# Joining two transposed 16-bit planes with one alternating ScalarE copy in an attention and expert kernel

## The chip, the cores and the metric

The kernel runs on one core of a Trainium2 chip. Its metric is the device time of one execution in microseconds, as the median of several runs. Lower is better.

## What is computed

A transformer layer in float32 on 2 x 512 tokens of width 512: layer norm, grouped-query attention with a sliding window of 64 (32 query heads, 8 key/value heads, head size 128), and a mixture of 8 experts of which each token takes the best 2. The sum of both is added to the input.

```python
def _L0_attn_ref(x, wq, wk, wv, wo):
    q = (x @ wq.T)...; k = (x @ wk.T)...; v = (x @ wv.T)...
    o = _gqa_swa_attention(q, k, v, 64)       # softmax(q k^T / sqrt(128), masked) v
    return o @ wo.T
def _L0_ffn_ref(x, W_gate, b_gate, W_e, b_e):
    logits = x @ W_gate + b_gate
    _, top_idx = jax.lax.top_k(logits, 2)
    y_all = jax.nn.relu(jnp.einsum('bsd,edh->bseh', x, W_e) + b_e)
    return jnp.take_along_axis(y_all, top_idx[..., None], axis=2).mean(axis=2)
xn = _layernorm(x)
x = x + _L0_attn_ref(xn, ...) + _L0_ffn_ref(xn, ...)
```

## The kernel before

**Stages.** A first stage of some 80 us normalises the 8 tiles of 128 tokens, makes the values of all heads and routes the tokens to experts (up to 23 tiles of 128 gathered rows). Then eight passes follow, one for each key/value head: passes 0 to 6 run the loop body `a_pass`, pass 7 is `last_pass`. A pass takes about 73 us. It holds the key and query products of two halves of the tokens (`item`), eight units of attention (scores, exponential, value product, output product; a unit is 128 tokens with four heads) and up to three expert tiles.

**Precision.** Products of float32 are made from two rounded halves, hi and lo, with three matmuls. ScalarE makes each hi half (L648 for weights), GpSimd or VectorE the lo half.

**Transposes by DMA.** In passes 0 to 6 two things are transposed by a DMA instead of TensorE: the attention weights of a unit, and the gathered rows of an expert tile. The DMA transposes 16-bit values only. So a float32 tile is cut into two planes, the low and the high 16 bits of each value; both are transposed in one DMA, and the planes have to be put together again. That is what the change touches:
- `p_joined(g, u)` on ScalarE waits for the transpose of unit u and for the value product of the unit before, and writes `pT`. Its two copies are L767 (low plane) and L769 (high plane, which signals `pt_out`). TensorE's `heads` (L1365, p_o <- pT, v) waits for `pt_out`, and so does SyncE before the transpose of a unit two further on. It runs 56 times, 8 in each of 7 passes.
- `rows_joined(g, c)` on ScalarE waits for the transpose of the gathered rows and writes `planes[1]` from `planes[0]`. Its copies are L747 and L749 (which signals `x_joined`). SyncE waits for `x_joined` ahead of the next transposed rows and two weight loads, GpSimd ahead of gathers, and ScalarE itself ahead of `rows_hi` (L755 to L759). It runs 23 times.

Each second copy waits for the first by a semaphore of ScalarE's own (`pt_low`, `x_low`). In both functions the first copy writes the even 16-bit places of the target and the second the odd ones; both read 512 values in a row.

**Order on ScalarE.** Each engine runs its instructions in order, and the order is written by hand in `a_step`. Around the joins of step s of a pass it is: at step 2 the join of unit 0 first, the exponential (L796), the hi half of unit 0's output (L774), the hi halves of the second expert weights, the join of unit 1 and the join of the second rows, then the expert output (L822). At step 3 come the exponential and the copy of the last query item into qT (L658), for which the scores of step 4 wait (L1405). At step 4 the hi halves of the third expert weights (`e2a`, `e2b`, L648, loaded from `in_we`) come last; step 5 begins with the join of unit 3, for which the value product of unit 3 waits.

Of the kernel before, what the change touches and what calls it, by code (L numbers as in the profile page):

```python
# [7 lines left out]
T = ROWS // P  # L8
TB = NTOK // P
KC = DM // P  # L10
# [12 lines left out]
MP = -(-MT // G)  # L23
# [78 lines left out]
def build(nc, x, wq, wkv, wo, wg, bg, we, be, out):  # L102
    fp32, f32r, bf16 = mybir.dt.float32, mybir.dt.float32r, mybir.dt.bfloat16
    u32, i32, u16 = mybir.dt.uint32, mybir.dt.int32, mybir.dt.uint16
# [12 lines left out]
    with ctx:  # L117
        def sb(name, shape, dt=fp32):
            return ctx.enter_context(nc.sbuf_tensor(name, shape, dt))
# [4 lines left out]
        def sem(name):  # L124
            return ctx.enter_context(nc.semaphore(name))
# [20 lines left out]
        pT = sb("pT", [P, 2, HG, W])  # L146
        p_planes = [sb(f"p_planes{i}", [P, 2, 2, 2 * P], u16) for i in range(2)]
        pT_planes = [sb(f"pT_planes{i}", [P, 2 * 4, P], u16) for i in range(2)]
# [4 lines left out]
        planes = [sb(f"planes{i}", [P, 2 * DM], u16) for i in range(2)]  # L153
        xgT_planes = planes[0][:, :].rearrange("p (a c) -> p a c", c=P)
# [87 lines left out]
        s_mm, s_read, s_max, s_top, s_sum = sem("s_mm"), sem("s_read"), sem("s_max"), sem("s_top"), sem("s_sum")  # L242
        p_exp, p_inv, p_norm = sem("p_exp"), sem("p_inv"), sem("p_norm")
        pt_mm, pt_out = sem("pt_mm"), sem("pt_out")
        p_split, pt_low = sem("p_split"), sem("pt_low")
        p_turned = [sem("p_turned0"), sem("p_turned1")]
        o_mm, o_hi, o_lo = sem("o_mm"), sem("o_hi"), sem("o_lo")
        out_mm, out_acc = sem("out_mm"), sem("out_acc")
        idx_done = sem("idx_done")
        xg_in = [sem("xg_in0"), sem("xg_in1")]  # L250
        xt_in, x_low, x_joined = sem("xt_in"), sem("x_low"), sem("x_joined")
        x_hi, x_kept, x_lo = sem("x_hi"), sem("x_kept"), sem("x_lo")
        y_mm, y_bias, y_relu = sem("y_mm"), sem("y_bias"), sem("y_relu")
        y_added = sem("y_added")
# [26 lines left out]
        def unit(g, u):  # L281
            return FREE + g * T + u
# [343 lines left out]
        def _(act):  # L626
# [116 lines left out]
            def rows_joined(g, c, last):  # L743

                act.wait_ge(xt_in, g * (16 * MP) + 16 * (c + 1))
                joined = planes[1][:, :].rearrange("p (a c h) -> p a c h", a=KC, h=2)
                nc.scalar.copy(joined[:, :, :, 0], xgT_planes[:, 0:KC, :]).then_inc(x_low, 1)  # L747
                act.wait_ge(x_low, g * MP + c + 1)
                nc.scalar.copy(joined[:, :, :, 1], xgT_planes[:, KC:2 * KC, :]).then_inc(x_joined, 1)  # L749

            def rows_hi(g, c):

# [8 lines left out]
            def p_joined(g, u):  # L761

                b = u % 2
                act.wait_ge(p_turned[b], P_FREE + g * (8 * T) + 16 * (u // 2 + 1))
                act.wait_ge(o_mm, unit(g, u))
                joined = pT[:, :, :, :].rearrange("p j h q -> p (j h q)").bitcast(u16).rearrange("p (a c h) -> p a c h", a=4, h=2)
                nc.scalar.copy(joined[:, :, :, 0], pT_planes[b][:, 0:4, :]).then_inc(pt_low, 1)  # L767
                act.wait_ge(pt_low, g * T + u + 1)
                nc.scalar.copy(joined[:, :, :, 1], pT_planes[b][:, 4:8, :]).then_inc(pt_out, 1)  # L769

            def heads_hi(g, u):

# [4 lines left out]
            def a_step(g, s, joining):  # L777
# [6 lines left out]
                if joining and s == 1:  # L784
                    rows_joined(g, 0, last)
                    rows_hi(g, 0)
                if s != 3 and 2 <= s <= T + 1:
                    p_joined(g, s - 2)
# [18 lines left out]
                if s == 2:  # L807
                    heads_hi(g, 0)
                    act.wait_ge(y_mm, tile(g, 1))
                    for name in ("e1a", "e1b"):  # L810
                        hi(name, arrived(g, name, last))
                    p_joined(g, 1)
                if tile_at(JOIN_STEP, s, last) is not None:
                    rows_joined(g, JOIN_STEP[s], last)
# [17 lines left out]
                if s == T + 1:  # L832
                    rows_joined(g + 1, 0, False)
# [671 lines left out]
```

## Time and profile before

| | |
|---|---|
| median of 3 runs | 656.6 us (656.39 to 660.66) |
| the profiled execution | 662.7 us, span 660.6 us |
| TensorE matmul busy | 644.4 us (98%) |
| TensorE weight load busy | 539.3 us (82%) |
| VectorE busy | 377.3 us (57%) |
| ScalarE busy | 382.9 us (58%) |
| GpSimd busy | 300.4 us (45%) |
| mean granted TensorE clock | 0.994 |

The span is the time from the first to the last instruction of the profiled execution. Busy time of matmuls counts their pipelined overlap, so consecutive matmuls of 0.39 us start 0.23 us apart. An idle time is put down to what ended last before it.

### The profile page before, as it was taken

What the parts mean: (1) busy time and instruction counts of PE and PEld (TensorE: products, weight loads), DVE (VectorE), ACT (ScalarE), POOL (GpSimd) and SP (SyncE); (2) the same over time, 40 slices, a digit from 0 to 9 for tenths busy, and PEclk for the clock granted to TensorE, in tenths of its full rate; (3) what the DMA queues carried; (4) which work ended last, traced back from release to release, by engine and by line L of the source; (5) the groups of instructions that cost most, each with busy time, mean ns of one, the idle gap of its engine ahead of it and who ended that gap; (6) DMA issues with size and microseconds to landing.
All of it is one profiled execution on the core that took longest, in us unless ns stands there. A gap on an engine that the chain in (4) does not pass through costs nothing.

```text
span 660.6 us, 9846 instructions
## 1 busy us (share of the span) xinstructions
PE 644.4 (98%) x3164; PEld 539.3 (82%) x3164; DVE 377.3 (57%) x774; ACT 382.9 (58%) x638; POOL 300.4 (45%) x279
## 2 busy tenths in 40 slices
PE   8999999899999999999999999999999999999997
PEld 8888887688888887788878888788888887788885
DVE  6623168543777267743877278744876286732553
ACT  4661277644775466834774367745774377646752
POOL 3272167420954165621854067423863086424533
PEclk9999999799999999999999999999999999999999
DMA  8554859545795469645885569535985569534444
GB/s 295 200 208 177 224 147 206 128 86 173 167 230 109 115 177 207 158 85 173 199 198 111 134 185 234 123 65 188 233 181 107 169 147 240 109 74 158 101 118 153
DMA packets 129860, 107.23 MB, mean 162 GB/s; under 512 B 88241, under 2 KB 103601, under 8 KB 129841
## 3 DMA queue, kind: packets, MB, share of 16 engines
q1 hardware_dynamic: 124064, 92.58, 52.3%
q0 software_dynamic: 5776, 14.42, 11.0%
q8 instruction: 9, 0.15, 0.1%
q14 instruction: 11, 0.08, 0.0%
HBM read 69.23 MB, written 17.04 MB: 131 GB/s over the span
## 4 chain that ended last, share of the span: by engine, by line
PE 61%; issue 12%; DMA 7%; DVE 7%; ACT 6%; POOL 5%; SPq 2%; POOLq 0%; ACTq 0%; DVEq 0%
PE p_item L1210 21%; PE p_out L1348 11%; PE p_item L1255 6%; DMA stage<-in_we 5%; PE p_out L1354 5%; PE p_o L1365 5%; PE p_scores L1405 3%; PE p_y L1210 3%; DMA pT_planes<-p_planes 2%; POOL w_e_lo L511 2%; PE p_scores L1441 1%; DVE p_planes L1126 1%; ACT pT L767 1%; PE p_item L1271 1%; ACT ring L796 1%
## 5 line engine op out<-in xcount | busy, mean ns | idle before, releaser
L511 POOL TENSOR_TENSOR w_e_lo<-stage,w_e_hi 128x1024 fp32r<-128x1024 f32 x46 | 110.3, 2434 | 158.9 <-ACT w_e_hi L648 158.9
L1210 PE MATMUL p_item<-xT_hi,w_q_hi 128*128 128x512 f32 x256 | 108.0, 422 | 0.0
L1210 PE MATMUL p_item<-xT_hi,w_q_lo 128*128 128x512 f32 x256 | 100.8, 394 | 0.0
L1210 PE MATMUL p_item<-xT_lo,w_q_hi 128*128 128x512 f32 x256 | 100.3, 392 | 0.0
L1348 PE MATMUL p_out<-w_o_hi,oT_hi 128*128 128x512 f32 x252 | 99.2, 394 | 0.2
L1348 PE MATMUL p_out<-w_o_lo,oT_hi 128*128 128x512 f32 x252 | 98.2, 390 | 0.0
L1063 DVE TENSOR_TENSOR acc<-p_out,acc 128x512 f32<-128x512 f32 x63 | 43.2, 686 | 87.5 <-PE p_out L1354 87.5
L1365 PE MATMUL p_o<-pT,v 128*128 128x256 f32 x256 | 67.3, 385 | 5.9 <-ACT pT L769 5.9
L1354 PE MATMUL p_out<-w_o_hi,oT_lo 128*128 128x512 f32 x252 | 67.6, 390 | 0.0
L517 POOL TENSOR_TENSOR carry<-iota_e 128x1 f32<-128x1 f32 x69 | 17.6, 255 | 108.8 <-ACT y L822 61.9
L1405 PEld LDWEIGHTS p_scores<-kT,qT 128*128 128x128 f32 x448 | 59.0, 194 | 8.7 <-issue 5.1
L796 ACT ACTIVATE ring<-ring 128x384 f32<-128x384 f32 x56 | 29.3, 523 | 61.4 <-DVE ring L1109 61.4
L1405 PE MATMUL p_scores<-kT,qT 128*128 128x96 f32 x448 | 58.8, 275 | 3.5 <-ACT qT L658 3.5
L1365 PEld LDWEIGHTS p_o<-pT,v 128*128 128x128 f32 x256 | 48.1, 190 | 17.1 <-ACT pT L769 8.3
L774 ACT CAST oT_hi<-p_o 128x512 fp32r<-128x512 f32 x56 | 32.8, 585 | 49.7 <-PE p_o L1365 49.7
L1116 DVE TENSOR_REDUCE rsum<-ring 128x4 f32<-128x384 f32 x56 | 31.0, 553 | 51.2 <-ACT ring L796 51.2
L1126 DVE COPY p_planes<-p_pt 128x384 uint16<-128x384 uint16 x112 | 57.2, 552 | 4.4
L1083 DVE TENSOR_TENSOR oT_lo<-p_o,oT_hi 128x512 fp32r<-128x512 f32 x64 | 44.0, 687 | 25.9 <-ACT oT_hi L774 20.1
L1210 PEld LDWEIGHTS p_item<-xT_hi,w_q_lo 128*128 128x128 f32 x256 | 48.3, 189 | 11.3
L1348 PEld LDWEIGHTS p_out<-w_o_hi,oT_hi 128*128 128x128 f32 x252 | 47.3, 188 | 12.3 <-DVE acc L1063 2.7
L1210 PEld LDWEIGHTS p_item<-xT_lo,w_q_hi 128*128 128x128 f32 x256 | 48.6, 190 | 9.4
L1210 PEld LDWEIGHTS p_item<-xT_hi,w_q_hi 128*128 128x128 f32 x256 | 48.6, 190 | 9.0
(202 smaller groups left out, 1315.6 us busy)
## 6 DMA issues: line engine op xcount, KB each, us to landing
stage<-in_we SPq DMA_DIRECT2D x46, 512.0 KB, 4.5
stage<-in_wq SPq DMA_DIRECT2D x16, 512.0 KB, 5.8
stage<-in_wo SPq DMA_DIRECT2D x16, 512.0 KB, 7.7
be_b<-in_be SPq DMA_DIRECT2D x23, 256.0 KB, 3.7
v_rows<-qT SPq DMA_DIRECT2D x16, 256.0 KB, 2.1
v<-v_rows SPq DMA_DIRECT2D x16, 256.0 KB, 3.5
y_rows<-y POOLq DMA_DIRECT2D x3, 768.0 KB, 6.2
acc<-in_x SPq DMA_DIRECT2D x8, 256.0 KB, 9.0
```

The lines of the kernel that those rows point to most:

```text
L511: nc.gpsimd.tensor_tensor(lo_ap, staged(name), F(hi_ap), ALU.subtract).then_inc(w_split, 1)
L774: nc.scalar.copy(oT[0][:, :, :].rearrange("p h (c q) -> p c h q", c=4), p_o[:, :].rearrange("p (c h q) -> p c h q", c=4, h=HG)).then_inc(o ...
L796: nc.scalar.activation(pr[:, s % 2, :, :], pr[:, s % 2, :, :], ACT.Exp).then_inc(p_exp, 1)
L1063: nc.vector.tensor_tensor(acc[:, u, :], src[:, :], acc[:, u, :], ALU.add).then_inc(out_acc, 1)
L1083: nc.vector.tensor_tensor(oT[1][:, :, :].rearrange("p h (c q) -> p c h q", c=4), p_o[:, :].rearrange("p (c h q) -> p c h q", c=4, h=HG), F ...
L1126: nc.vector.tensor_copy(p_planes[s % 2][:, :, :, at:at + KW], parts[:, i, :, :, :]).then_inc(p_split, 1)
L1210: ins = nc.tensor.matmul(out_ap, a, b, start=(n == 1), stop=(n == 3 * len(terms)))
L1255: ins = nc.tensor.matmul(p_item[n % 2][:, cols], a, b, start=(k + i == 0), stop=(k + 1 == KC and i == 2), skip_group_check=True)
L1348: nc.tensor.matmul(output_bank(u, last)[:, :], oT[0][:, h, :], w_o[n][:, h, :], start=(h + n == 0), stop=False)
L1354: ins = nc.tensor.matmul(output_bank(u, last)[:, :], oT[1][:, h, :], w_o[0][:, h, :], start=False, stop=(h == HG - 1))
L1365: ins = nc.tensor.matmul(p_o[:, jj * 256:(jj + 1) * 256], v[:, b, t, jj, :], pT[:, jj, :, :], start=True, stop=True)
L1405: ins = nc.tensor.matmul(p_rows[:, c, 0:KW], qT[:, b, 4 * t + c, :, :], kT[:, b, keys], start=True, stop=True, skip_group_check=True)
```

## The change

In both functions the two copies of 512 values become one copy of 1024. It writes the target in order, and its read pattern takes a value of the low plane, then the value at the same place of the high plane, 512 values (1024 bytes) further on, and so on. The semaphores `pt_low` and `x_low` and the waits on them are gone. `pt_out` and `x_joined` are signalled by the one copy. Nothing else differs.

```diff
             def rows_joined(g, c, last):
 
                 act.wait_ge(xt_in, g * (16 * MP) + 16 * (c + 1))
-                joined = planes[1][:, :].rearrange("p (a c h) -> p a c h", a=KC, h=2)
-                nc.scalar.copy(joined[:, :, :, 0], xgT_planes[:, 0:KC, :]).then_inc(x_low, 1)
-                act.wait_ge(x_low, g * MP + c + 1)
-                nc.scalar.copy(joined[:, :, :, 1], xgT_planes[:, KC:2 * KC, :]).then_inc(x_joined, 1)
+                nc.scalar.copy(planes[1][:, :].rearrange("p (a c h) -> p a c h", a=KC, h=2),
+                               xgT_planes[:, :, :].rearrange("p (h a) c -> p a c h", h=2)).then_inc(x_joined, 1)
...
                 act.wait_ge(o_mm, unit(g, u))
-                joined = pT[:, :, :, :].rearrange("p j h q -> p (j h q)").bitcast(u16).rearrange("p (a c h) -> p a c h", a=4, h=2)
-                nc.scalar.copy(joined[:, :, :, 0], pT_planes[b][:, 0:4, :]).then_inc(pt_low, 1)
-                act.wait_ge(pt_low, g * T + u + 1)
-                nc.scalar.copy(joined[:, :, :, 1], pT_planes[b][:, 4:8, :]).then_inc(pt_out, 1)
+                nc.scalar.copy(pT[:, :, :, :].rearrange("p j h q -> p (j h q)").bitcast(u16).rearrange("p (a c h) -> p a c h", a=4, h=2),
+                               pT_planes[b][:, :, :].rearrange("p (h a) c -> p a c h", h=2)).then_inc(pt_out, 1)
```

## Rows read from the trace of the kernel before

**Rows 1.** The page's first part: busy us, share of span, instructions, by engine.

```profile
PE 644.4 (98%) x3164; PEld 539.3 (82%) x3164; DVE 377.3 (57%) x774; ACT 382.9 (58%) x638; POOL 300.4 (45%) x279
```

**Rows 2.** Waits of TensorE: who waited for whom, total us, times, longest us.

```profile
PE p_o L1365 <- ACT pT L769: 5.9, 6, 2.9
PE p_scores L1405 <- ACT qT L658: 3.5, 3, 1.4
```

**Rows 3.** ScalarE's groups by line and shape: busy us, mean ns | idle before.

```profile
L648 ACT CAST w_e_hi<-stage 128x1024 fp32r<-128x1024 f32 x46 | 47.4, 1049 | 5.8 <-DMA stage<-in_we 5.6
L767 ACT COPY pT<-pT_planes 128x512 uint16<-128x512 uint16 x56 | 43.7, 781 | 3.1 <-DMA pT_planes<-p_planes 3.0
L769 ACT COPY pT<-pT_planes 128x512 uint16<-128x512 uint16 x56 | 43.6, 778 | 1.8
...
L747 ACT COPY planes<-planes 128x512 uint16<-128x512 uint16 x23 | 17.7, 772 | 0.0
...
L680 ACT COPY planes<-ring 128x512 uint16<-128x512 uint16 x16 | 9.1, 630 | 0.0
...
L755 ACT CAST xgT_hi<-planes 128x512 fp32r<-128x512 f32 x8 | 5.1, 632 | 0.0
```

**Rows 4.** TensorE's timeline, the nine waits: start, length, instruction [idle before, releaser].

```profile
94.57 1.13 PE L1365 MATMUL p_o<-pT,v 128*128 128x256 f32 x4 [0.38 <-ACT pT L769]
...
103.92 1.13 PE L1405 MATMUL p_scores<-kT,qT 128*128 128x96 f32 x8 [0.91 <-ACT qT L658]
...
120.69 1.65 PE L1365 MATMUL p_o<-pT,v 128*128 128x256 f32 x3 [2.91 <-ACT pT L769]
...
255.49 1.13 PE L1405 MATMUL p_scores<-kT,qT 128*128 128x96 f32 x8 [1.40 <-ACT qT L658]
...
269.85 1.13 PE L1365 MATMUL p_o<-pT,v 128*128 128x256 f32 x4 [0.47 <-ACT pT L769]
...
342.80 1.13 PE L1365 MATMUL p_o<-pT,v 128*128 128x256 f32 x4 [0.63 <-ACT pT L769]
...
415.96 1.13 PE L1365 MATMUL p_o<-pT,v 128*128 128x256 f32 x4 [0.81 <-ACT pT L769]
...
548.19 1.13 PE L1405 MATMUL p_scores<-kT,qT 128*128 128x96 f32 x8 [1.14 <-ACT qT L658]
...
562.78 1.13 PE L1365 MATMUL p_o<-pT,v 128*128 128x256 f32 x4 [0.70 <-ACT pT L769]
```

**Rows 5.** ScalarE's timeline ahead of the wait at 342.80 (pass 3, unit 3).

```profile
340.24 1.05 ACT L648 CAST w_e_hi<-stage 128x1024 fp32r<-128x1024 f32 x1 [0.16 <-DMA stage<-in_we]
341.19 0.76 ACT L767 COPY pT<-pT_planes 128x512 uint16<-128x512 uint16 x1
341.99 0.76 ACT L769 COPY pT<-pT_planes 128x512 uint16<-128x512 uint16 x1
```

**Rows 6.** ScalarE's timeline in pass 1, steps 2 and 3.

```profile
177.02 0.80 ACT L767 COPY pT<-pT_planes 128x512 uint16<-128x512 uint16 x1
177.85 0.79 ACT L769 COPY pT<-pT_planes 128x512 uint16<-128x512 uint16 x1
178.50 0.77 ACT L747 COPY planes<-planes 128x512 uint16<-128x512 uint16 x1
179.31 0.78 ACT L749 COPY planes<-planes 128x512 uint16<-128x512 uint16 x1
179.95 0.59 ACT L822 ACTIVATE y<-p_y 128x512 f32<-128x512 f32 x1
...
180.85 0.58 ACT L658 COPY qT<-p_item 128x512 f32<-128x512 f32 x1
```

**Rows 7.** TensorE's timeline in pass 1, value product of unit 1, then step 4's scores.

```profile
180.82 1.02 PE L1365 MATMUL p_o<-pT,v 128*128 128x256 f32 x4
181.68 1.03 PE L1405 MATMUL p_scores<-kT,qT 128*128 128x96 f32 x8
```

**Rows 8.** Stretches: us, busy us (instructions) of PE, PEld, DVE, ACT, POOL, granted clock, DMA share, GB/s.

```profile
120.00:127.00 7.00, 6.32 (x20) 5.39 (x21) 5.14 (x10) 5.99 (x10) 3.59 (x5) 0.53 0.36 59
127.00:160.00 33.00, 33.00 (x152) 27.48 (x151) 13.61 (x25) 13.19 (x21) 6.11 (x8) 1.00 0.46 112
```

More of the change, by code:

```diff
@@ L244, in build @@
         pt_mm, pt_out = sem("pt_mm"), sem("pt_out")
-        p_split, pt_low = sem("p_split"), sem("pt_low")
+        p_split = sem("p_split")
         p_turned = [sem("p_turned0"), sem("p_turned1")]
@@ L250, in build @@
         xg_in = [sem("xg_in0"), sem("xg_in1")]
-        xt_in, x_low, x_joined = sem("xt_in"), sem("x_low"), sem("x_joined")
+        xt_in, x_joined = sem("xt_in"), sem("x_joined")
         x_hi, x_kept, x_lo = sem("x_hi"), sem("x_kept"), sem("x_lo")
```

## The prediction

> **What bounds the kernel now.** I read the page first. TensorE is busy for 644.4 of 660.6 us, ScalarE for 382.9 [rows 1], so time can only be won where TensorE waits. The view of waits, cut to TensorE, is therefore the second one. Only two of its lines point at ScalarE behind a join of planes: 5.9 us in six waits of the value product p_o for the second copy into pT (L769), and 3.5 us in three waits of the score product for the qT copy (L658) [rows 2]. That is 9.4 us in all, and it is the whole prize. The third view, TensorE's timeline, gives each wait its place [rows 4]. Six stand ahead of p_o: 0.38, 2.91, 0.47, 0.63, 0.81 and 0.70 us (the third to sixth ahead of unit 3 of passes 2, 3, 4 and 6; the 2.91 is unit 3 of pass 0, the 0.38 its unit 0). Three stand ahead of the scores of step 4: 0.91, 1.40 and 1.14 us, in passes 0, 2 and 6. The fourth view, ScalarE's timeline, shows what precedes such a wait, and its groups by line and shape [rows 3] give the price of each copy.
>
> **What is removed and added.** 56 pairs into pT (781 and 778 ns) and 23 pairs into planes[1] (about the same) become 79 single copies of 1024 16-bit values [rows 3]. One wait on ScalarE's own semaphore goes with each pair. A pair holds ScalarE's queue from its first start to the start of what follows: 177.02 to 178.50 is 1.48 us for pT, 178.50 to 179.95 is 1.45 us for planes [rows 6]. Its result is ready 1.56 us after the start (341.19 to 341.99 + 0.76) [rows 5].
>
> **Price of the new copy.** No row shows a copy of 1024 16-bit values, nor one whose read jumps 1024 bytes between neighbours. Near rows bound it [rows 3]:
> - Count: 1024 elements of 32 bits take 1049 ns, 512 take 632, so an element costs (1049 - 632)/512 = 0.81 ns and the fixed part is about 215 ns. L680 reads 16-bit values two apart and writes 512 of them contiguously in 630 ns: neither 16-bit width nor that read costs anything or gains anything. If the jumping read is also free, the copy takes 1.05 us. That is the lower end.
> - Today's joins read contiguously and write every second 16-bit value, and take 781, which is 150 ns more than L680. The new write is contiguous, as in L680, so this surcharge should go. If it stayed per element, 1024 values would take 215 + 1024 x (781 - 215)/512 = 1.35 us. That is the middle.
> - If every read that changes plane costs a second element time, it is 215 + 1024 x 1.62 = 1.87 us. That is the upper end; nothing in the trace supports it, and nothing excludes it.
>
> I take 1.05 us, because L680 is the nearest row: it too reads apart and writes in order, and runs at the plain rate. A rule about reads is weighed against that choice here. The Trainium skill (SBUF — State Buffer, Specifications) says that the memory has lines of 16 bytes and that full speed needs at least two hits on a line. Read strictly, the change makes every access a new line, and that speaks for the slow end. L680 doesn't test it, since four of its reads fall in 16 bytes. The skill's measurement on VectorE (Vector Engine (DVE) Microarchitecture Reference, Measured stream behaviour on trn2) has two sides: 1.73 ns against 1.054 per column where one source hops at every element, but the full rate where a single read stream alternates between two regions. The second is this change's pattern, though on another engine; no row here shows either. An estimate by that page's ratio of 1.64 is 215 + 1024 x 0.81 x 1.64 = 1.58 us, and the kernel's time would then stand still.
>
> **What of it lies on the path.** With 1.05 us the queue is held for 0.95 us (the wide casts start about 0.1 us before their predecessor ends: 340.24, 1.05 long, is followed at 341.19 [rows 5]). ScalarE saves (1.48 + 1.45)/2 - 0.95 = 0.52 us per pair, 79 x 0.52 = 41 us in all. Most of that lies beneath TensorE's work and is worth nothing.
> - Ahead of p_o of unit 3: the last half of the third expert weights arrives, L648 casts it, then comes the pair, then the product [rows 5]. The DMA decides when this begins, so only the pair's length to ready counts: 1.56 - 1.05 = 0.51 us. Four of the six waits are longer than that. The two of 0.38 and 0.47 us hold it nearly, since a wait costs about 0.11 us more than its idle time: a p_o group is 1.13 us long after a wait [rows 4] and 1.02 without one [rows 7]. 6 x 0.51 = 3.1 us.
> - Ahead of the scores of step 4: ScalarE runs without a break through a pair for pT, a pair for planes, the expert's output, the exponential and then the qT copy that the scores need [rows 6]. Two pairs: 2.93 - 2 x 0.95 = 1.03 us. All three waits hold it (the 0.91 with those 0.11): 3 x 1.03 = 3.1 us.
> - In the other passes the scores are not waited for, but only just: in pass 1 the qT copy ends at 180.85 + 0.58 = 181.43 and the scores start at 181.68 [rows 6, 7]. Nothing is won there, and it is where a slower copy would be paid.
> - SyncE queues the next transposes and weight loads behind pt_out and x_joined, and GpSimd its gathers behind x_joined. Both come sooner; neither is a wait of TensorE in these rows, so nothing is added.
>
> The sum is 3.1 + 3.1 = 6.2 us. The profiled execution took 662.7 us (span 660.6) and would take 656.5. It is itself 6.1 us above the median of 656.6, so I subtract the 6.2 from the median: 650.4 us. What stands next in each place is TensorE's own work; the long wait of pass 0 keeps 2.4 us, and that is a weight load, which the change doesn't touch.
>
> **The rivals.**
> - Slower, by the read. A join of 1.87 us holds the queue 1.77 us, 0.30 more than now, and is ready 0.31 us later. The scores of step 4 have next to no slack in any pass, so seven passes pay 2 x 0.30 less about 0.05: 3.9 us. p_o of unit 3 waits in five passes, and the other two are counted as on the brink, which no row here shows: 7 x 0.31 = 2.2; unit 0 of pass 0 adds 0.3. That is +6.4 us: 663.0. For it: the read has no precedent in the trace. Against it: L680. It decides from a copy of about 1.56 us upward, which is break-even both for the queue and for the ready time.
> - Slower still: if a jump costs two more element times (2.7 us a copy, 1.14 more on the queue than now), the same places give 7 x 2.3 + 7 x 1.14 = 24 us: 681.
> - Middle: the copy takes 1.35 us, a pair saves 0.22 on the queue and 0.21 to ready. 6 x 0.21 + 3 x 0.43 = 2.6 us: 654.0, within what can be told from no change. The saving may also be in full and be swallowed, if the weight loads arrive no sooner and the scores then wait for the late transpose: that too ends between 652 and 656.
> - More is won, by the clock. Behind the 2.91 us wait of pass 0 the granted clock is 0.53 for seven microseconds, against 1.00 in the stretch after [rows 8]. That is close to 1.2 instead of 2.4 GHz. The 6.32 us of matmuls there are 6.32 x 0.53 = 3.35 us at full clock, so the dip costs 3.0 us. Waits of up to 1.40 us have no dip behind them [rows 4]; if the wait of 2.4 us that is left has none either, the time is 647.4. Against it: the wait shrinks by a sixth only, and the median's executions may not have the dip at all.
> - The change doesn't do what it says: the copy could be issued as two instructions. Then the own-semaphore wait alone goes, 0.03 us a pair (177.85 against 177.02 + 0.80 [rows 6]), and the time stays at 656.
>
> **How the numbers follow.** Full rate as summed 0.50 (650.4, alone 647.5 to 653); full rate with the clock 0.08 (647.4); middle, swallowed or not done 0.16 (652 to 656); slow read 0.22 (663.0); slower still 0.04. The likeliest gives the prediction, 650.4. The range reaches from 646.5 to 663.5: it leaves out the last case, the upper half of the slow read and a little beneath. About 1% is what a measurement here tells from no change: 650.0 and 663.2. Half of the first case falls below 650.0, with the clock's case that is 0.33 faster. Half of the slow read and what is worse is above 663.2: 0.16 slower. The rest, 0.51, is within 1%.
>
> **What would show it.** The new L746 and L764 rows at 1.05 us with 56 and 23 instances, and ScalarE's busy time down by 40 us, show the price; 1.35 or 1.6 to 1.9 us names the rival. TensorE's waits for pT should be down to some 2.8 us, nearly all in pass 0, and those for qT under 0.4 us. The prediction is wrong if the copies are short and these waits remain (then a DMA ends them), if the clock row of 120 to 127 us changes, or if a new wait of TensorE for another engine appears.

## The result and the profile after

| | before | after |
|---|---|---|
| median of 17 runs | 656.85 us | 651.75 us |
| lowest to highest | 656.03 to 664.1 | 650.35 to 655.91 |
| ratio, 95% interval | | 0.9911 [0.9893, 0.9930] |
| profiled execution (span) | 662.7 (660.6) us | 650.93 (648.8) us |

The change makes the kernel 0.9% faster: 5.1 us by the medians, 5.8 us by the ratio. That is clear of the noise, and within the 1% that I called "same". The prediction was 650.4 us, 6.2 us less than before.

ScalarE's groups of the changed kernel (line, copy, count | busy us, mean ns | idle before) answer to [rows 3]:

```profile
L764 ACT COPY pT<-pT_planes 128x1024 uint16<-128x1024 uint16 x56 | 65.7, 1173 | 1.0 <-DMA pT_planes<-p_planes 0.9
L648 ACT CAST w_e_hi<-stage 128x1024 fp32r<-128x1024 f32 x46 | 47.4, 1048 | 6.2 <-DMA stage<-in_we 6.1
...
L746 ACT COPY planes<-planes 128x1024 uint16<-128x1024 uint16 x23 | 26.9, 1170 | 0.0
```

The join is one instruction of 1.17 us where the two took 781 and 778 ns. It is 0.12 us more than a wide cast of as many elements. The waits of TensorE answer to [rows 2]:

```profile
PE p_o L1361 <- ACT pT L764: 2.6, 3, 1.7
...
PE p_scores L1401 <- ACT qT L658: 0.7, 1, 0.7
```

9.4 us of waits in nine places became 3.3 us in four. TensorE's timeline places them, as [rows 4] did (start, length, instruction [idle before, releaser]):

```profile
103.73 1.13 PE L1401 MATMUL p_scores<-kT,qT 128*128 128x96 f32 x8 [0.70 <-ACT qT L658]
...
119.33 1.13 PE L1361 MATMUL p_o<-pT,v 128*128 128x256 f32 x4 [1.70 <-ACT pT L764]
...
407.46 1.13 PE L1361 MATMUL p_o<-pT,v 128*128 128x256 f32 x4 [0.68 <-ACT pT L764]
...
479.68 1.13 PE L1361 MATMUL p_o<-pT,v 128*128 128x256 f32 x4 [0.22 <-ACT pT L764]
```

The 0.22 us stands in pass 5, where before there was none. The wait of pass 0 fell from 2.91 to 1.70 us, 1.2 us, of which a join that is ready 0.39 us sooner is only a third. ScalarE's timeline shows the rest: the second half of the third expert weights began its cast at 117.18 us, against 118.14 before, though SyncE issued its loads at nearly the same time in both.

```profile
117.18 1.05 ACT L648 CAST w_e_hi<-stage 128x1024 fp32r<-128x1024 f32 x1 [0.15 <-DMA stage<-in_we]
118.13 1.15 ACT L764 COPY pT<-pT_planes 128x1024 uint16<-128x1024 uint16 x1
```

This wait also scatters with the execution: it is 3.0 us in pT_only and 1.5 us in queue_held and in slow_join. Two of the three waits for qT that went, those of passes 2 and 6, have such a cause as well. ScalarE was idle for 1.63 and 1.38 us ahead of the join of unit 1 there, until the transpose had landed. Its timeline of before, in pass 2:

```profile
250.99 0.79 ACT L767 COPY pT<-pT_planes 128x512 uint16<-128x512 uint16 x1 [1.63 <-DMA pT_planes<-p_planes]
```

In pass 1, ScalarE's timeline answers to [rows 6]. The two joins hold the queue for 2.16 us (173.01 to 175.17) where the two pairs held it 2.93 us:

```profile
173.01 1.18 ACT L764 COPY pT<-pT_planes 128x1024 uint16<-128x1024 uint16 x1
174.09 1.17 ACT L746 COPY planes<-planes 128x1024 uint16<-128x1024 uint16 x1
175.17 0.59 ACT L818 ACTIVATE y<-p_y 128x512 f32<-128x512 f32 x1
```

The stretch of [rows 8] (us, busy us of PE, PEld, DVE, ACT, POOL, granted clock, DMA share, GB/s) has no clock dip in this execution, though the prediction wanted this row unchanged:

```profile
120.00:127.00 7.00, 7.00 (x37) 5.91 (x36) 5.95 (x12) 4.92 (x8) 5.29 (x6) 1.00 0.56 131
```

So the two profiled spans differ by more than the kernels do: 11.8 us against 5.1 in the medians. Of it 6.1 us are the waits above and about 3.0 the dip of before. The remaining 2.7 us are not assigned in full, but part of them lies at a place that the prediction did not look at. The waits above are those of TensorE's matmuls. Its weight loads (PEld) have one more in the kernel before, that of the output product for VectorE's sum into acc, and it is gone in the changed kernel:

```profile
PEld p_out L1348 <- DVE acc L1063: 2.7, 6, 0.5
```

One small wait is new, 0.4 us for VectorE's ring (L1260) in the first stage.

### The profile page after: what moved, and what is told of

It is laid out like the page before. It is cut to its first block, busy times and chain, and to the rows that moved or that the text cites. A ratio compares the mean times of both kernels' runs of the same rounds, so it can differ in the third digit from the quotient of the medians.

```text
span 648.8 us, 9761 instructions
## 1 busy us (share of the span) xinstructions
PE 638.5 (98%) x3164; PEld 537.7 (83%) x3164; DVE 377.1 (58%) x774; ACT 355.4 (55%) x559; POOL 300.1 (46%) x279
## 3 DMA queue, kind: packets, MB, share of 16 engines
q0 software_dynamic: 5776, 14.42, 10.7%
## 4 chain that ended last, share of the span: by engine, by line
PE 60%; issue 17%; POOL 7%; DMA 6%; DVE 6%; ACT 2%; SPq 1%; POOLq 0%; ACTq 0%; DVEq 0%
PE p_item L1206 20%; PE p_out L1344 11%; PE p_out L1350 6%; PE p_o L1361 6%; PE p_item L1251 4%; DMA stage<-in_we 4%; PE p_scores L1401 4%; PE p_y L1206 4%; POOL w_e_lo L511 3%; DMA stage<-in_wkv 1%; POOL w_o_lo L511 1%; PE p_y L1374 1%; PE p_scores L1437 1%; POOL ring L580 1%; DMA pT_planes<-p_planes 1%
## 5 line engine op out<-in xcount | busy, mean ns | idle before, releaser
L1361 PE MATMUL p_o<-pT,v 128*128 128x256 f32 x256 | 66.0, 380 | 2.6 <-ACT pT L764 2.6
L764 ACT COPY pT<-pT_planes 128x1024 uint16<-128x1024 uint16 x56 | 65.7, 1173 | 1.0 <-DMA pT_planes<-p_planes 0.9
L658 ACT COPY qT<-p_item 128x512 f32<-128x512 f32 x64 | 37.3, 582 | 34.3 <-PE p_item L1206 34.0
```

The costliest lines, as they stand in the source:

```text
L658: nc.scalar.copy(qT[:, b, :, n, :], src[:, :].rearrange("p (j q) -> p j q", j=NQ)).then_inc(item_out, 1)
L764: nc.scalar.copy(pT[:, :, :, :].rearrange("p j h q -> p (j h q)").bitcast(u16).rearrange("p (a c h) -> p a c h", a=4, h=2), pT_planes[b][: ...
L1361: ins = nc.tensor.matmul(p_o[:, jj * 256:(jj + 1) * 256], v[:, b, t, jj, :], pT[:, jj, :, :], start=True, stop=True)
```

## The experiments

Each join is described by two times, both read from timelines: *ready*, from its first start to the end of its last copy, and *held*, from its first start to the start of what follows on ScalarE.

**Again, beside three variants.** The changed kernel itself, measured anew.

> The changed kernel itself, beside the three that follow. The measured copies last 1.17 us, so a pair holds ScalarE's queue 1.07 us in place of 1.46 and its result is ready after 1.17 in place of 1.56 us: 0.39 us less in both. By the waits of the kernel before, 6 x 0.39 + 3 x 0.78 = 4.7 us less than before, 0.7%. A rival holds that the gain is the clock dip of pass 0, seen in the profiled execution of before alone: then the ratio should scatter with it and the other parts of this call should show nothing of their own.

0.9900 [0.9879, 0.9921], 652.6 against 658.85 us. The gain holds: 6.6 us by the ratio. Its profile did have a clock dip, behind a wait of TensorE for pT of 1.83 us in pass 0, seen in the stretches:

```profile
115.00:120.00 5.00, 3.45 (x16) 2.51 (x14) 2.27 (x4) 3.21 (x4) 3.51 (x3) 1.00 1.11 206
120.00:125.00 5.00, 4.72 (x19) 4.04 (x20) 3.94 (x8) 4.86 (x8) 2.35 (x5) 0.69 0.35 63
```

So the dip comes and goes with the execution, on the changed kernel too. The gain does not hang on it: of the runs beside one another here, those with a mean granted clock of 0.999 or 1.000 have a median of 657.7 us before (14 runs) and of 652.0 us with the change (4 runs). Whether the shorter wait makes the dip rarer is open; it stood behind 2.91 and 1.83 us, and not behind 1.70.

**One half of the change at a time.**

```diff
 pT_only:   p_joined    one copy;  rows_joined two copies as before
 rows_only: rows_joined one copy;  p_joined    two copies as before
```

> Only the joins into pT are single copies; the gathered rows keep two. Theory of the waits: 6 x 0.39 (ahead of the value product) + 3 x 0.39 (one of the two pairs ahead of the step 4 scores) = 3.5 us less than before, ratio 0.9947. Rival, that the gain comes from the queues of SyncE and GpSimd that x_joined opens: about 0. ScalarE's busy time should fall by 56 x 0.386 = 22 us.

> Only the joins of gathered rows are single copies. Theory of the waits: 3 x 0.39 = 1.2 us less than before, ratio 0.998. Rival, that x_joined releases what matters: most of the 5 us of the whole change, ratio 0.993. ScalarE's busy time should fall by 23 x 0.375 = 8.6 us.

pT_only: 0.9968 [0.9951, 0.9986]. rows_only: 0.9966 [0.9944, 0.9988]. Both halves gain about 0.3%. Neither is nothing, and rows_only is far from the whole change, so x_joined's release is not the main cause. The split was not the expected one: pT_only falls just short of its 0.9947 and rows_only does somewhat better than 0.998, which is inside its interval. The 23 joins of rows are worth as much as the 56 of pT within the intervals, so their number is not what counts. A place where both count is shown below, at queue_held.

**The same copy the other way round.** One copy of 1024 that reads in order and writes spaced.

```diff
-nc.scalar.copy(planes[1][:, :].rearrange("p (a c h) -> p a c h", a=KC, h=2),
-               xgT_planes[:, :, :].rearrange("p (h a) c -> p a c h", h=2))
+nc.scalar.copy(planes[1][:, :].rearrange("p (n h) -> p h n", h=2),
+               planes[0][:, :].rearrange("p (h n) -> p h n", h=2))
```

> One copy of 1024 values as in the change, but in the other order: it reads the planes one after the other and writes every second 16-bit place, first the even ones, then the odd ones, as the two copies before did. If the surcharge of a spaced 16-bit write (150 ns per 512) is per element, the copy lasts 1.35 us and 6 x 0.21 + 3 x 0.43 = 2.6 us are won, ratio 0.996. If it is per instruction, it lasts 1.20 us and the time is that of the change, ratio 0.993. That also tells whether the alternating read is what costs the 0.12 us above the 1.05 of a wide copy.

```profile
L764 ACT COPY pT<-pT_planes 128x1024 uint16<-128x1024 uint16 x56 | 76.5, 1366 | 1.1 <-DMA pT_planes<-p_planes 1.1
```

1.37 us a copy, and 0.9956 [0.9940, 0.9972]. The surcharge of the spaced write is per element, and the order of the loops inside the one copy decides about half of the gain.

**Forms of a copy by themselves.** 24 copies behind the stored output.

> The changed kernel, with 24 extra copies on ScalarE after all output is stored, eight forms three times, each 16-bit to 16-bit in the on-chip memory: in order to in order (1024), the change's alternating read (1024), contiguous read with spaced write (1024), alternating read of 512 and of 2048, a read that goes round eight places 256 bytes apart, a read of every eighth value (16 bytes apart), and a spaced read with in-order write (2 x 512). The time of the kernel grows by the extra copies and means nothing. If a jump of the read costs a fixed part, 512, 1024 and 2048 all lie the same 0.12 us above 0.63, 1.05 and 1.87; if it is per element, they lie 0.06, 0.12 and 0.25 above. If every access of a new place costs another element time, the eight-place and the 16-byte reads take 1.9 us; if only two places in turn are served at the full rate, the alternating read is near 1.1 and those two near 1.9.

The last form was described wrongly there: it reads in order and writes alternately to two places 1024 bytes apart. All three repeats of each form agree to the nanosecond. From ScalarE's timeline, in the order of the list (the 6.58 us stand behind the store of the output):

```profile
653.00 1.04 ACT L897 COPY stage<-acc 128x1024 uint16<-128x1024 uint16 x1 [6.58 <-DMA out<-acc]
...
654.07 1.16 ACT L897 COPY stage<-acc 128x1024 uint16<-128x1024 uint16 x1
...
655.26 1.33 ACT L897 COPY stage<-acc 128x1024 uint16<-128x1024 uint16 x1
...
656.62 0.67 ACT L897 COPY stage<-acc 128x512 uint16<-128x512 uint16 x1
...
657.33 2.12 ACT L897 COPY stage<-acc 128x2048 uint16<-128x2048 uint16 x1
...
659.48 1.91 ACT L897 COPY stage<-acc 128x1024 uint16<-128x1024 uint16 x1
...
661.42 1.99 ACT L897 COPY stage<-acc 128x1024 uint16<-128x1024 uint16 x1
...
663.44 4.70 ACT L897 COPY stage<-acc 128x1024 uint16<-128x1024 uint16 x1
```

| form | us | above in order |
|---|---|---|
| 1024, in order to in order | 1.04 | |
| 1024, read alternates between two places | 1.16 | 0.12 |
| 1024, spaced write | 1.33 | 0.29 |
| 512, alternating read | 0.67 | about 0.05 |
| 2048, alternating read | 2.12 | about 0.24 |
| 1024, read goes round eight places | 1.91 | 0.87 |
| 1024, read 16 bytes apart | 1.99 | 0.95 |
| 1024, write alternates between two places | 4.70 | 3.66 |

(The in-order time of 512 and 2048 values is not among the forms; it is taken as 1.04 us less or more by 0.81 ns an element, the slope of the wide and narrow casts.) The alternating read costs per element, but only about 0.1 ns. Eight places in turn, or a step of 16 bytes, cost a whole further element time of 0.85 to 0.93 ns. The rule of the Trainium skill (SBUF — State Buffer, Specifications), that each crossing to a new line pays, agrees with eight places and with the step of 16 bytes; for two places in turn the measurement differs from a strict reading of it, and the measurement decides. The Trainium skill (Vector Engine (DVE) Microarchitecture Reference, Measured stream behaviour on trn2) states an exception for VectorE: a single read stream that alternated between two regions ran at the full read rate. ScalarE comes near it here, with 1.16 us against 1.04 in order. The same alternation on the side of the write is the costliest form by far.

**Ready sooner, but the queue held as long.** The changed kernel with a copy of 340 spare values behind each join.

```diff
 nc.scalar.copy(pT..., pT_planes[b]...).then_inc(pt_out, 1)
+nc.scalar.copy(spare[:, 1, :], spare[:, 0, :]).then_inc(spare_p, 1)
```

> The changed kernel, with a copy of 340 spare float32 values on ScalarE behind each join, so that the result is ready after 1.17 us as in the change but the queue is held for about 1.5 us as before. Theory of two terms: the ready term of 6 x 0.39 = 2.3 us stays, the queue term of 3 x 0.78 = 2.3 us goes: ratio about 0.9965 to before. If the queue were all that mattered, 1.000; if the ready time were, 0.992.

0.9994 [0.9973, 1.0015]: nothing that can be told from noise is left of the gain. ScalarE's timeline shows a join ready after 1.18 us and the queue held 1.45 us, as before the change (174.18 to 175.63):

```profile
174.18 1.18 ACT L771 COPY pT<-pT_planes 128x1024 uint16<-128x1024 uint16 x1
175.26 0.48 ACT L775 COPY spare<-spare 128x340 f32<-128x340 f32 x1
175.63 1.17 ACT L750 COPY planes<-planes 128x1024 uint16<-128x1024 uint16 x1
```

My theory of two terms that add up had 0.9965, which lies outside the interval. TensorE's waits (us, times, longest; the last line is of its weight loads) show what takes the place of the old ones:

```profile
PE p_o L1371 <- ACT pT L771: 3.0, 5, 1.5
PE p_out L1354 <- DVE acc L1069: 2.0, 7, 0.3
PE p_scores L1411 <- ACT qT L661: 0.9, 1, 0.9
...
PEld p_out L1354 <- DVE acc L1069: 5.0, 7, 0.7
```

The wait of the output product for VectorE's sum into acc is not new: it is the one that the weight loads of before had for 2.7 us in six passes, now grown. The timelines of pass 2 show where it comes from: the last cast of the third expert weights, the value product behind it, and the output product after that. First before (its value product, at 269.85, is in [rows 4]), then queue_held, then the changed kernel (pass 1):

```profile
267.28 1.05 ACT L648 CAST w_e_hi<-stage 128x1024 fp32r<-128x1024 f32 x1 [0.23 <-DMA stage<-in_we]
274.67 0.50 PE L1348 MATMUL p_out<-w_o_hi,oT_hi 128*128 128x512 f32 x1
...
263.51 1.05 ACT L651 CAST w_e_hi<-stage 128x1024 fp32r<-128x1024 f32 x1 [0.18 <-DMA stage<-in_we]
265.69 1.13 PE L1371 MATMUL p_o<-pT,v 128*128 128x256 f32 x4
269.42 0.69 DVE L1078 TENSOR_TENSOR xgT_lo<-p_y,xgT_hi 128x512 fp32r<-128x512 f32 x1 [0.53 <-ACT xgT_hi L764]
270.03 0.68 DVE L1069 TENSOR_TENSOR acc<-p_out,acc 128x512 f32<-128x512 f32 x1
270.77 0.50 PE L1354 MATMUL p_out<-w_o_hi,oT_hi 128*128 128x512 f32 x1 [0.31 <-DVE acc L1069]
...
189.16 1.05 ACT L648 CAST w_e_hi<-stage 128x1024 fp32r<-128x1024 f32 x1 [0.17 <-DMA stage<-in_we]
191.34 1.13 PE L1361 MATMUL p_o<-pT,v 128*128 128x256 f32 x4
195.97 0.39 PE L1344 MATMUL p_out<-w_o_hi,oT_hi 128*128 128x512 f32 x1
```

Between the cast and the output product ScalarE makes both joins of step 5, of unit 3 and of the third rows, and then the hi half of the rows (xgT_hi). VectorE waits for that, and the sum into acc stands behind it on VectorE. From cast to value product it is 2.57 us before and 2.18 in queue_held, the 0.39 that were expected. From cast to output product it is 7.39 and 7.26: some two thirds of what was won at the value product is given back at the output product, since both joins still hold ScalarE as long. In the changed kernel it is 6.81. These spacings are the same in passes 1 to 6 within 0.02 us in before and in queue_held. They fit the halves too: rows_only leaves the value product at 2.56 us and has the output product at 7.20, pT_only has 2.17 and 7.03. So the rows' joins count here too, and pT_only brings less than its ready time says. The profile does not account for all of what queue_held loses. Its spare buffer is not the reason: TensorE's first scores of pass 0 start at 81.3 us, against 80.8 and 81.6 in the two profiles of the change.

**The own-semaphore wait alone.**

```diff
 nc.scalar.copy(joined[:, :, :, 0], pT_planes[b][:, 0:4, :]).then_inc(pt_low, 1)
-act.wait_ge(pt_low, g * T + u + 1)
 nc.scalar.copy(joined[:, :, :, 1], pT_planes[b][:, 4:8, :]).then_inc(pt_out, 1)
```

> The kernel before with its two copies of each pair kept, but without ScalarE's wait on its own semaphore between them, so the second starts about 0.1 us before the first ends. A pair should hold the queue 1.34 us in place of 1.46: 6 x 0.13 + 3 x 0.26 = 1.6 us less, ratio 0.9976. If this alone brought the 5 us of the change, the shorter copies would not be the cause.

0.9965 [0.9948, 0.9982], where 0.9976 was expected. Over a third of the change's gain comes without touching the copies. Their starts are now 0.64 us apart, where they were 0.83 apart in [rows 6], since the second no longer waits for the end of the first:

```profile
175.79 0.78 ACT L766 COPY pT<-pT_planes 128x512 uint16<-128x512 uint16 x1
176.43 0.78 ACT L767 COPY pT<-pT_planes 128x512 uint16<-128x512 uint16 x1
177.06 0.79 ACT L747 COPY planes<-planes 128x512 uint16<-128x512 uint16 x1
```

The pair is held 1.27 us in place of 1.48. That is 0.2 us, more than the 0.12 that I had expected: the wait costs the lost overlap as well as the gap.

**Half a join, and a join as long as the slow rival's.**

```diff
 half_join: the one copy writes 512 of the 1024 values
 slow_join: the one copy, a wait for it on pt_low / x_low, and 512 of its values once more
```

> The changed kernel with each join writing only the first half of its values (512 16-bit values), so a part of the joining is left out. The copy should last about 0.7 us. This shows what a still shorter join could bring: TensorE's waits for ScalarE behind joins are 3.3 us after the change, of which 1.7 us in pass 0 end with a weight load. Expected 1 to 2 us below the change, ratio 0.989 to before. If it is 3 us or more below, joins hold more of TensorE than its waits say.

> The changed kernel with each join made longer: the single copy, a wait for it, and then half of it once more, so a join is ready after about 1.88 us and holds the queue 1.78 us. This is the size of the rival of the prediction in which the alternating read costs a second element time. By its sum, 7 x 0.55 + 7 x 0.31 + 0.3 = 6.4 us more than before: ratio 1.010. If the scores of step 4 had slack that the rows did not show, it is 1.004 or less.

half_join leaves out half of the joining, so its results are not those of the layer. It stands at 0.9865 [0.9840, 0.9890]. That is 2 to 3 us below the change by the ratios (0.9911 and 0.9900), where 1 to 2 were expected from the 3.3 us of waits that are left: joins hold somewhat more of TensorE than its matmuls' waits say. The change has taken two thirds of what could be had by shorter joins down to 0.68 us. slow_join: 1.0109 [1.0081, 1.0136], 665.44 against 658.41 us, +7.0 us where the prediction's rival had +6.4. Its waits of TensorE are at the two places where that rival put them, the step 4 scores in seven passes and the value product in eight places, and in every pass also at the output product, which the rival did not have:

```profile
PE p_o L1367 <- ACT pT L770: 5.5, 8, 1.5
PE p_scores L1407 <- ACT qT L658: 4.2, 7, 1.4
PE p_out L1350 <- DVE acc L1065: 2.6, 7, 0.4
```

Beside one another (us; the last time is from the start of the last cast of the third expert weights to the start of the output product, as above, median of passes 1 to 6):

| kernel | ready | held | cast to output product | ratio |
|---|---|---|---|---|
| slow_join | 1.89 | 1.80 | 8.05 | 1.0109 |
| before | 1.56 to 1.62 | 1.46 | 7.39 | 1 |
| queue_held | 1.18 | 1.45 | 7.25 | 0.9994 |
| no_own_wait | 1.42 | 1.27 | 7.03 | 0.9965 |
| write_jumps | 1.37 | 1.24 | 6.99 | 0.9956 |
| the change | 1.17 | 1.08 | 6.84, 6.80 | 0.9911, 0.9900 |
| half_join | 0.68 | 0.59 | 6.45 | 0.9865 |

The ratio falls with the held column in every line, though neighbouring lines often lie within each other's intervals. By ready alone, queue_held would stand beside the change. The fourth column says by which path: taken seven times, its difference to before is 4.6 us more for slow_join, 1.0 us less for queue_held and 4.1 us less for the change in its second profile. The rest of the change's gain is not assigned to a place.

**The join of unit 3 moved.** It had its planes long before, but stood behind casts that wait for a weight load.

```diff
-                if s != 3 and 2 <= s <= T + 1:
+                if s not in (3, 5) and 2 <= s <= T + 1:
                     p_joined(g, s - 2)
...
                 if s == 4:
+                    p_joined(g, 3)
                     act.wait_ge(y_mm, tile(g, 2))
                     for name in ("e2a", "e2b"):
```

> The changed kernel, with the join of unit 3 moved on ScalarE ahead of the hi halves of the third expert weights, where its planes have long been there and ScalarE waits for a DMA. TensorE's waits for pT of unit 3 (2.6 and 3.1 us in the two profiles of the changed kernel, nearly all of it) should go, and about 2.6 us of time with them: ratio about 0.987 to before. Rival: the weights' halves are late in turn and TensorE waits for those, or the exponential of step 5 is: no gain on the change, 0.991.

> The kernel before, two copies per join, with only the join of unit 3 moved as in the first kernel of this list. If the ready term of the change is what the wait ahead of unit 3 says, this order makes it worthless: the 5.5 us of waits ahead of unit 3 go (of them 2.9 in pass 0), and the kernel gains about 5 us without the change: ratio 0.992, and the change on top of it is worth only its queue term of 2.3 us.

unit3_first: 0.9848 [0.9816, 0.9880], 649.0 us: the best kernel of the study, 1.5% below before. Its waits of TensorE list none for pT any longer; its largest two in the passes are these:

```profile
PE p_out L1345 <- DVE acc L1060: 1.8, 1, 1.8
...
PE p_scores L1402 <- ACT qT L658: 0.7, 1, 0.7
```

two_copies_unit3_first: 0.9914 [0.9887, 0.9941]. Moving one line in the old kernel gains as much as the change. The change on top of the new order is still worth 0.9848/0.9914 = 0.993, with some 0.004 of uncertainty. That is 4.2 us by the medians; I had expected less, a queue term of 2.3 us, which the uncertainty just reaches. Its profile shows what is left open with the old copies: TensorE still waits 2.5 us for qT, and for acc in three passes.

```profile
PE p_scores L1406 <- ACT qT L658: 2.5, 2, 1.6
PE p_out L1349 <- DVE acc L1064: 1.9, 3, 0.9
```

**The join of the second rows moved as well,** from step 2 to step 3, behind the qT copy.

> As the kernel before this one in the list, and the join of the second gathered rows is also moved, behind the qT copy of step 3, so that the step 4 scores no longer wait for it. TensorE's waits for qT (0.7 to 1.1 us) should go: another 0.9 us, ratio about 0.9855. Rival: x_joined then comes later and SyncE loads the next weights later, which eats it.

0.9983 [0.9963, 1.0002]: all is lost. The wait for qT that was to go, 0.7 us in pass 0, is still there. TensorE's waits name a new place and ScalarE's timeline in pass 1 its cause:

```profile
PE p_out L1347 <- ACT oT_hi L770: 7.8, 6, 1.6
```

```profile
188.64 1.05 ACT L648 CAST w_q_hi<-stage 128x1024 fp32r<-128x1024 f32 x1 [3.50 <-DMA stage<-in_wq]
189.59 0.59 ACT L820 ACTIVATE y<-p_y 128x512 f32<-128x512 f32 x1
190.08 0.58 ACT L770 CAST oT_hi<-p_o 128x512 fp32r<-128x512 f32 x1
```

SyncE waits for x_joined ahead of the next query weights, so these are issued later: that wait of SyncE is 13.6 us in all here and 0.9 us in unit3_first. ScalarE waits 3.50 us for them, and the hi half of a unit's output stands behind that cast. ScalarE's idle time before these casts is 25.3 us in this kernel, against 10.7 in unit3_first and 9.3 in the changed one. The rival of that expectation held.

## Why the prediction was right

- *Where the time could come from*: right in the main. The nine waits shrank from 9.4 to 3.3 us and lay where the prediction put them. But they were not "the whole prize": a third place, the output product's wait for VectorE's sum into acc, was missing from the sum. Before, it shows only in the waits of the weight loads (2.7 us), and it goes too.
- *Price of the copy*: the term that was mis-sized. It had 1.05 us and the copy takes 1.17, because a read that alternates between two planes costs about 0.1 ns an element. L680, the row it went by, never leaves its neighbourhood. The surcharge of the spaced write went as it said, and stays per element where the write stays spaced (1.37 us measured, 1.35 named as the middle).
- *"Only the pair's length to ready counts"*: not so. Ahead of unit 3's product it counts, but queue_held kept the earlier ready time and gained nothing. What counts is the stretch from the cast to the output product, which holds two joins by their held time: 0.59 us less per pass in the change, 0.14 in queue_held.
- *The scores of step 4*: three waits with 1.03 us each. Two of them followed a late transpose in that one execution, and queue_held, with the old held time, has only the one of pass 0. So this term rests in part on chance.
- *The sum*: with 1.17 us its own working gives 6 x 0.39 + 3 x 0.78 = 4.7 us in place of 6.2; the medians gave 5.1, the ratios 5.8 and 6.6. The total was near by some luck: a copy taken too short, a place left out and waits of one execution made up for each other. In the change ready and held time shrink together, so the error did not show.
- *The break-even*: stated for the queue and the ready time alike, at 1.56 us. queue_held, held as long as before, stands at 0.9994: it is the queue's.
- *The slow rival*: its price is borne out by slow_join (7.0 us against 6.4), its places in part, since the output product's wait was not among them. What it needed, a second element time per read, occurs with eight places in turn and not with two.
- *The clock*: the row of 120 to 127 us did change, from 0.53 to 1.00, which the prediction had named as a sign against it. The dip varies with the execution, and runs without it show the gain as well. Subtracting the saving from the median, and not from the profiled 662.7 us, was the right basis.
- *The profile's signs*: the waits for pT were to be some 2.8 us, nearly all in pass 0, and are 2.6, of which 0.9 elsewhere. Those for qT were to be under 0.4 and are 0.7. ScalarE's busy time fell by 27.5 us (382.9 to 355.4) and not by 40. Of durations, 56 x 0.386 + 23 x 0.376 = 30 us went; the busy time fell by less, probably since the overlap of neighbouring copies is not counted twice in it. The forecast had used the shorter copy and the queue's time. The new wait of 0.4 us in the first stage was a sign against the prediction too, but is too small to matter.
- *The chances*: half of the slow read and the slower case are 0.15, not 0.16.

## What to carry to other kernels

Where a copy must interleave or split data on ScalarE, let the read jump between two places and the write run in order, in one instruction; ask of a shorter instruction how long it holds its queue, not only how soon its own result is there, and follow the path past the first product that waits for it to the next one. Before shortening an instruction that the critical engine waits for, look at what stands ahead of it in its queue: here one moved line that no longer let it stand behind a DMA was worth as much as the change, and the two together gave the best kernel. And move an instruction only with every semaphore that it signals in view: the second move pushed back a load on another queue and lost everything.

## What the runs showed of the hardware that was not expected

- A 16-bit copy on ScalarE that alternates its write between two places takes 4.70 us for 1024 values, 4.5 times the in-order copy, where the same alternation of the read takes 1.16.
- A read that goes round eight places (1.91 us) or steps by 16 bytes (1.99 us) pays nearly double, two places in turn almost nothing. I didn't try three to seven places, so where between two and eight it turns is open.
- A wait of an engine on its own previous instruction cost about 0.2 us a pair, since it forbids the overlap that two neighbouring copies otherwise have (their starts are 0.83 us apart with it and 0.64 without).
